# Two token tiles interleaved into one VectorE statistics instruction, in a fused channel-mixing and expert kernel

**Profile.** The page is one execution under the profiler, slowest core; times in us unless marked ns, Lnnn a source line. Parts: engine busy times, 40 slices in busy tenths (PEclk is TensorE's granted clock), DMA queues, the critical chain, the costliest instruction groups (busy, mean ns, idle before and its releaser), DMA issues.

```text
span 2831.5 us, 57118 instructions
## 1 busy us (share of the span) xinstructions
PE 2163.5 (76%) x16934; PEld 1849.6 (65%) x16934; DVE 2211.8 (78%) x8402; ACT 1627.4 (57%) x4712; POOL 1621.2 (57%) x5244
## 2 busy tenths in 40 slices
PE   7998988989899898998989989865544445544544
PEld 6887777877777787877777778754324445444444
DVE  6999999999999999999999999985433445534442
ACT  6887777777777777777777778732211122211222
POOL 5776777777777777777777777787211121112210
PEclk9999999999999999999999999997676777767678
DMA  4444444444444444444444444443749999999999
GB/s 158 164 150 142 156 138 163 145 154 148 149 159 142 150 150 149 151 151 155 154 150 150 149 153 146 153 149 127 263 155 397 402 409 407 411 413 405 396 404 409
DMA packets 212038, 614.36 MB, mean 217 GB/s; under 512 B 18704, under 2 KB 21072, under 8 KB 178832
## 3 DMA queue, kind: packets, MB, share of 16 engines
q1 hardware_dynamic: 186128, 459.68, 45.9%
q10 hardware_dynamic: 17408, 134.22, 11.5%
q0 software_dynamic: 8192, 16.79, 2.0%
HBM read 324.31 MB, written 286.33 MB: 216 GB/s over the span
## 4 chain that ended last, share of the span: by engine, by line
DVE 58%; DMA 20%; PE 8%; POOL 7%; issue 5%; SPq 1%; ACT 1%; DVEq 0%; POOLq 0%; ACTq 0%
DVE Y L650 17%; DVE st L657 13%; DVE st L642 11%; DMA Y<-row_scratch 7%; DVE cidx L674 6%; DMA out_dram<-Y 5%; DVE cand L672 5%; DMA tok_scratch<-Y,RU_all 4%; DMA tok_scratch<-G,RU_all 2%; POOL F L423 2%; PE bank L890 1%; PE bank L1024 1%; PE bank L921 1%; PE bank L1041 1%; PE bank L937 1%
## 5 line engine op out<-in xcount | busy, mean ns | idle before, releaser
L423 POOL TENSOR_SCALAR F<-Y,pr 128x128 f32<-128x128 f32 x2048 | 717.4, 370 | 26.6 <-POOL pr L416 0.5
L650 DVE SCALAR_TENSOR_TENSOR Y<-bank,pr,Y 128x128 f32<-128x128 f32 x2048 | 571.3, 342 | 57.2 <-PE bank L890 37.0
L519 ACT ACTIVATE F<-Y,pr 128x128 f32<-128x128 f32 x1984 | 607.7, 389 | 4.6 <-POOL pr L416 4.6
L1041 PE MATMUL bank<-ident,X 128*128 128x128 f32 x2048 | 297.6, 315 | 328.2 <-DVE Y L871 120.9
L890 PE MATMUL bank<-BT,X 128*128 128x128 f32 x4096 | 511.1, 277 | 11.7 <-DVE Y L650 10.6
L921 PE MATMUL bank<-F 128*128 128x128 f32 x4096 | 502.3, 276 | 7.8 <-ACT F L519 7.6
L1041 PEld LDWEIGHTS bank<-ident,X 128*128 128x128 f32 x2048 | 281.5, 166 | 344.1 <-DVE Y L871 124.2
L890 PEld LDWEIGHTS bank<-BT,X 128*128 128x128 f32 x4096 | 484.3, 193 | 16.6 <-DVE Y L650 16.2
L921 PEld LDWEIGHTS bank<-F 128*128 128x128 f32 x4096 | 478.1, 192 | 14.1 <-ACT F L519 11.3
L609 ACT ACTIVATE Y<-bank 128x512 f32<-128x512 f32 x256 | 141.5, 599 | 592.1 <-PE bank L1041 383.9
L657 DVE BATCH_NORM_STATS2 st<-Y 128x6 f32<-128x128 f32 x2048 | 443.2, 280 | 9.3
(11 more groups left out here) (133 smaller groups left out, 2332.6 us busy)
## 6 DMA issues: line engine op xcount, KB each, us to landing
X<-in_x_dram SPq DMA_DIRECT2D x256, 512.0 KB, 4.0
tok_scratch<-Y SPq DMA_DIRECT2D x256, 512.0 KB, 2.8
X<-tok_scratch SPq DMA_DIRECT2D x64, 2048.0 KB, 17.9
out_dram<-Y ACTq DMA_DIRECT2D x64, 2048.0 KB, 13.4
X<-in_L_ffn_weight_dram SPq DMA_DIRECT2D x20, 1024.0 KB, 8.6
kept_scratch<-G SPq DMA_DIRECT2D x16, 512.0 KB, 3.9
Y<-in_L_ffn_weight_dram SPq DMA_DIRECT2D x8, 1024.0 KB, 11.5
Y<-kept_scratch SPq DMA_DIRECT2D x10, 512.0 KB, 27.8
```

The costliest lines, as they stand in the source:

```text
L423: ins = pool.tensor_scalar(z2[:, (2 * a + h) % 3, i % 4, :], Y[:, a % RY, i, :], pr[:, a % RP, 8 + i:9 + i], 1.0, ALU.mult, ALU.mult)
L519: ins = act.activation(zT[:, w % 2, 4 * h + i, :], Y[:, w % RY, 4 * h + i, :], ACT.Copy, scale=pr[:, t % RP, 4 * h + i:4 * h + i + 1])
L650: ins = dve.scalar_tensor_tensor(tile, bank[h][:, (i % 4) * 128:(i % 4 + 1) * 128], pr[:, (a - 18) % RP, i:i + 1], tile, ALU.mult, ALU.add)
L1041: ins = pe.transpose(bank[m % TB][:, i * 128:(i + 1) * 128], xin[n % NW][:, q // 4, (q % 4) * 4 + i, :], ident[:, :])
```

**Old kernel.**

- time, median of 3 runs: 2836.01 us (2829.41 to 2838.95)
- profiled execution: 2833.31 us, span 2831.5 us
- VectorE (DVE) busy: 2211.8 us, 78%
- TensorE (PE) busy: 2163.5 us, 76%
- ScalarE (ACT) busy: 1627.4 us, 57%
- GpSimd (POOL) busy: 1621.2 us, 57%
- statistics, lines 642 and 657: 416.5 and 443.2 us, 2048 instructions each

**Task.**

```python
def _ln_c(v, eps=1e-6):                      # over the 128 channels of a place
    m = jnp.mean(v, axis=1, keepdims=True)
    s = jnp.var(v, axis=1, keepdims=True)
    return (v - m) / jnp.sqrt(s + eps)

xn = _ln_c(x)
gram = einsum('bcn,bdn->bcd', xn, xn) / N
x = x + einsum('oc,bcn->bon', w, einsum('bcd,bdn->bcn', gram, xn))

t = to_tokens(x)                             # 16 x 16384 tokens x 128
n = _ln_t(t)                                 # the same over a token, eps=1e-5
# gate: softmax over the tokens, the 8 best tokens of each of 64 experts,
# their weighted sum through a two-layer gelu network per expert,
# and the result added back onto the chosen tokens
t = t + ffn(n, gate_w, gate_b, weight1, weight2)
```

**Modification.**

`bn_stats` is given two tiles with the channels as the outer and the tile as the inner dimension, so that the even elements it sees are tile i and the odd ones tile i+1. Its two halves are then the statistics of two tokens, and `variance` only scales and shifts the summed squared deviation. The same is done for the gathered rows.

```diff
-        st = sb("st", [128, 2, 24, 6])
-        wk = sb("wk", [128, 4, 24])
+        st = sb("st", [128, 2, 12, 6])
+        wk = sb("wk", [128, 3, 24])
...
-                src = st[:, t % 2, 0:w, :]
-                diff, both, sq, part = (wk[:, i, 0:w] for i in range(4))
+                src = st[:, t % 2, 0:w // 2, :].rearrange("p i (e f) -> p (i e) f", e=2)
                 pool.wait_ge(st_ready, CH[t])
-                pool.tensor_tensor(diff, src[:, :, 1], src[:, :, 4], ALU.subtract)
                 if w == 24:
-                    pool.tensor_tensor(tg[:, :], src[:, 16:24, 1], src[:, 16:24, 4], ALU.add)
-                settle(pool.tensor_tensor(both, src[:, :, 2], src[:, :, 5], ALU.add))
-                pool.tensor_tensor(sq, diff, diff, ALU.mult)
-                pool.tensor_scalar(wk[:, 3, 0:8], wk[:, 1, 0:8], 4.0 / C, 4.0e-6, ALU.mult, ALU.add)
-                settle(pool.tensor_scalar(wk[:, 3, 8:w], wk[:, 1, 8:w], 4.0 / C, 4.0e-5, ALU.mult, ALU.add))
-                pool.tensor_tensor(vv[:, s, 0:w], sq, part, ALU.add).then_inc(v_ready, 1)
+                    pool.tensor_scalar(tg[:, :], src[:, 16:24, 1], -1.0, 1.0, ALU.mult, ALU.mult)
+                pool.tensor_scalar(vv[:, s, 0:8], src[:, 0:8, 2], 4.0 / C, 4.0e-6, ALU.mult, ALU.add)
+                pool.tensor_scalar(vv[:, s, 8:w], src[:, 8:w, 2], 4.0 / C, 4.0e-5, ALU.mult, ALU.add).then_inc(v_ready, 1)
...
-                for i in range(8):
-                    ins = dve.bn_stats(st[:, t % 2, i, :], Y[:, u % RY, i, :])
+                for i in range(0, 8, 2):
+                    ins = dve.bn_stats(st[:, t % 2, i // 2, :], Y[:, u % RY, i:i + 2, :].rearrange("p i c -> p c i"))
...
-                for i in range(4 * h, 4 * h + 4):
-                    ins = dve.bn_stats(st[:, a % 2, 8 + i, :], Y[:, a % RY, i, :])
+                for i in range(4 * h, 4 * h + 4, 2):
+                    ins = dve.bn_stats(st[:, a % 2, 4 + i // 2, :], Y[:, a % RY, i:i + 2, :].rearrange("p i c -> p c i"))
...
-                        for k in range(K):
-                            if b == B - 1 and k % 2 == 0:
+                        for k in range(0, K, 2):
+                            if b == B - 1:
...
-                            ins = dve.bn_stats(st[:, t % 2, 16 + k, :], G[:, k, :])
+                            ins = dve.bn_stats(st[:, t % 2, 8 + k // 2, :], G[:, k:k + 2, :].rearrange("p k c -> p c k"))
```

More of the change, by code:

```diff
@@ L729, in weigh_means @@
                 dve.wait_ge(u_step, b + 1)
-                dve.scalar_tensor_tensor(wsum[:, :], tg[:, :], -0.5, rw[:, :], ALU.mult, ALU.mult, accum_out=wt[:, 0:1]
+                dve.scalar_tensor_tensor(wsum[:, :], tg[:, :], 1.0, rw[:, :], ALU.mult, ALU.mult, accum_out=wt[:, 0:1]
                                          ).then_inc(wt_ready, 1)
```

**Forecast.** VectorE was taken to bound the main stage at 7.45 us a step, then TensorE at 6.75; a step of about 7.05 us saves 0.4 us over 256 steps, about 102 us, giving 2735 us, range 2680 to 2845.

**Effect.** Run time went down by 4.5%.

The changed kernel takes 2707.79 us (median of 4 runs, 2707.45 to 2710.38) against 2835.88 us before: a ratio of 0.9553, 95% interval 0.9536 to 0.9571. That is 128 us less. The profiled execution has a span of 2705.7 us against 2831.5 us.

What follows compares the result with a forecast made beforehand.

Steps and rivals of the forecast that it cites:

- VectorE sets the main stage: In the main stage, two thirds of the time, VectorE is the limit, working 7.17 of 7.45 us a step.
- The saving of a pair: Two single-tile statistics instructions merged into one: about 0.42 us becomes 0.35, saving 0.07 us, 8 times a step, 0.57 us.
- TensorE takes over at 6.75 us a step: Main stage after the change: VectorE needs only 6.6 us a step, so TensorE at 6.75 us becomes the limit.
- The mean step of 7.05 us: Main stage: neither engine fills a step entirely, so a step goes from 7.45 to about 7.05 us, 0.4 us saved.
- the GpSimd instructions saved give almost nothing: Each step's four small saved GpSimd instructions give almost nothing, except some slack in the chain to the reciprocal root.
- A quarter idle: Main stage: GpSimd, busy 378 of 500 us or 5.6 us a step, was called a quarter idle.
- The likeliest case: Statistics reads: interleaved reading, neighbouring elements 512 bytes apart, runs at the same rate; the kernel takes 2735 us.
- way to a slower kernel: Strided statistics reads cost 0.7 ns an element, a pair 0.53 us, VectorE 0.9 us more a step; slower had chance 0.26.
- the last part is not touched: The last third of the kernel, where the images are turned back, is not touched by the change.

**Why the prediction was right, and where it was not.**

The forecast was 2735 us, 102 us faster; it came out 128 us faster, at 2707.79 us.

**The cause.** VectorE filled the steps before, and the merged statistics take less of it: 3.18 us became 2.75 us in a step in which the chain of waits is VectorE's throughout, and the step went from 7.51 to 7.04 us. With VectorE's part of the change alone (the changed kernel with GpSimd's variance as long as before) the kernel took 2754.58 us against 2832.59, 78 us of the gain. The rest, 47 to 50 us, needs the shorter chain on GpSimd.

**That VectorE sets the main stage** was right. With the short variance alone, and VectorE's statistics as before, such a step takes 7.47 us against 7.51.

**The saving of a pair**, forecast as 0.07 us, was 0.055 us, so 0.44 us a step and not 0.57. The forecast let a single tile occupy VectorE for 0.21 us, the busy time of the statistics over their count. That counts one instruction of each row of four or eight at its full 0.28 us, although the next one on the engine overlaps its end. Inside a row the instructions start every 0.193 us for one tile and every 0.330 us for two, so 0.137 us is for 128 elements. Only 0.055 us is fixed cost, and only that can be merged away. The Trainium skill, "VectorE: DVE Perf Modes", section "The TRN2 errata — SBUF-src ops pay a fixed extra latency per instruction", says that a fixed latency lies between instructions and that many small tiles pay it each time. The trace agrees in kind: 128 elements more made the start of the next one 0.137 us later, not 0.193.

**That TensorE takes over at 6.75 us a step** was wrong for most steps. VectorE keeps the steps in which it also picks rows (7.04 us) and the four plain ones of each later image (6.25 us), though TensorE has no idle time in three of those four either. TensorE takes over only in the plain steps of the first image (6.48 us) and at the images' borders. With one of its eight gram products left out, those fell to 6.25 us and the others stayed; with one more statistics instruction left out, the others fell by its 0.33 us, but for one plain step in each image. The 6.75 us was TensorE's busy time over the number of steps, with the border work and modelled ends in it, and not what a step needs.

**The mean step of 7.05 us** was met (7.06), and that is luck. The saving on VectorE was smaller than forecast and less of it was cut off by TensorE, and it took the shorter GpSimd chain, to which the forecast gave nothing: with that chain as long as before, a step of an image takes 114.36/16 = 7.15 us.

**That the GpSimd instructions saved give almost nothing** was the step that failed. It also explains the missing 26 us: counted at 0.4 us a step, the last 15 steps were to give 6 us and the opening before the first MAX8 nothing, and they gave 14 and 12. "A quarter idle" is an average over a stage. In the two ends VectorE is not full (busy for 42 of the 60 us from 20 to 80 us), and the chain through GpSimd (statistics, variance, seed on ScalarE, root) sets the pace. A step of the opening took 3.46 us, and 2.86 us with the short variance; of the chain of waits in the last 15 steps 85.4 us of 123.6 lay on GpSimd, and 62.9 of 109.8 with it. The short variance alone took 10.5 us off the opening and 13.8 us off the last 15 steps, and the kernel took 2799.28 us against 2832.59. And in the steps between, from the third image on, GpSimd's chain becomes the limit as soon as VectorE is faster: with the changed statistics and the long variance an image takes 114.36 us against 112.77. The two parts alone give 78 and 33 us, and together 125 to 128 us, by which timing of the kernel before one takes. The 14 to 17 us between lie there: over steps 1 to 241 the long variance costs 4.8 us with the old statistics and 22.6 us with the new.

**The clock.** About 5 us of the gain in the profiled executions are none of these. At three image borders of the kernel before, the granted clock fell to 1.2 GHz and the border took 1.6 us longer; in the changed kernel it fell at none, with the short variance or the long one, so these 5 us lie in the 78. Why it fell was not found.

**The stride.** The likeliest case took reading at 512 bytes apart as free, and it nearly is: 6 ns for 256 elements, and about 10 us in the kernel (2696.45 us when the two tiles are read one after the other). The forecast's way to a slower kernel, about 3060 us, rested on 0.7 ns an element, taken from a two-input instruction that writes with a stride. That price did not carry over to a one-input read.

**That the last part is not touched** was right: 841.8 us before and 841.6 after.

**What to carry to other kernels.**

Where an instruction keeps two sets of sums, for even and odd elements, two tiles interleaved by the access pattern give two results for one fixed cost, and the merging behind it goes away. Price such a merger by the distance between starts inside a row of equal instructions, less the elements' time, not by mean duration or by busy time over count. Before calling a saving on a partly idle engine worthless, look at the stretches where the bounding engine is not full, the opening and the drain, and at what the idle engine's chain will be once the bounding one is faster.

**What was not expected of the hardware.**

Statistics of 256 float32 elements read in turn from two rows 512 bytes apart took 415 ns, and 409 ns when contiguous. The row of the two-input strided write, 1042 against 685 ns for 512 elements, is therefore no general price of a stride; why that one is slow was not tried.
